# Splitting a PSUM copy of the last layer between ScalarE and VectorE, with both engines' orders changed around it

**Profile.** One profiled execution on the slowest core, in us unless ns is written; L12 is line 12 of the kernel. 1 busy time (PEld: TensorE's weight loads), 2 busy tenths in 40 slices (PEclk: granted clock), 3 DMA queues, 4 the chain that ended last, 5 costly groups with the idle time before them and its releaser, 6 DMA issues.

```text
span 16433.2 us, 765019 instructions
## 1 busy us (share of the span) xinstructions
PE 14761.1 (90%) x346258; PEld 9084.1 (55%) x346258; DVE 11756.3 (72%) x12554; ACT 8705.5 (53%) x10416; POOL 143.8 (1%) x155
## 2 busy tenths in 40 slices
PE   9889799989997899998998898999989899899988
PEld 9855455534443555555555555555555555555555
DVE  5578455556666677777777777777777777777777
ACT  1111111169997555555565555555555555555555
POOL 0011000000000000000000000000000000000000
PEclk9899899999998999999999999999999999999999
DMA  6599677767775111111111111111111111111111
GB/s 209 182 314 364 156 173 175 171 134 157 155 154 128 30 42 41 39 42 38 41 39 42 38 42 38 42 38 42 38 42 39 41 38 42 40 41 42 38 42 36
DMA packets 1566913, 1457.12 MB, mean 89 GB/s; under 512 B 639076, under 2 KB 1509044, under 8 KB 1553588
## 3 DMA queue, kind: packets, MB, share of 16 engines
q1 hardware_dynamic: 1528628, 1269.99, 32.0%
q0 software_dynamic: 35072, 138.42, 2.4%
HBM read 867.04 MB, written 541.08 MB: 86 GB/s over the span
## 4 chain that ended last, share of the span: by engine, by line
PE 50%; ACT 8%; issue 8%; DVE 2%; ACTq 0%; DMA 0%; DVEq 0%; SPq 0%
PE l_ps_conv L1553 30%; PE l_ps_x L1540 9%; ACT l_grid L1715 5%; PE l_ps_y L1530 3%; PE l_ps_conv L1564 3%; PE l_ps_conv L1570 2%; PE l_ps_x L1511 2%; ACT l_spectrum L1696 1%; ACT l_gated L1745 1%; DVE l_x_res L1862 1%; DVE l_acc L1846 1%; PE l_ps_x L1530 1%; DVE l_wide L1827 0%; PE l_ps_y L1540 0%; PE l_ps_x L1522 0%
## 5 line engine op out<-in xcount | busy, mean ns | idle before, releaser
L1846 DVE SCALAR_TENSOR_TENSOR l_acc<-l_grid,l_w_dw,l_acc 128x1024 f32<-128x1024 f32 x4096 | 5231.2, 1282 | 91.7
L1553 PE MATMUL l_ps_conv<-l_grid,l_diag 32*32 32x512 f32 x147456 | 5070.7, 599 | 124.6 <-issue 66.1
L1553 PEld LDWEIGHTS l_ps_conv<-l_grid,l_diag 32*32 32x32 f32 x147456 | 2990.3, 103 | 2037.1 <-issue 998.6
L1827 DVE TENSOR_TENSOR l_wide<-l_wide,l_gain 128x1536 f32<-128x1536 f32 x1024 | 1753.7, 1753 | 835.6 <-ACT l_wide L1706 817.0
L1540 PE MATMUL l_ps_x<-l_to_pixel,l_wide 64*64 64x64 f32 x81920 | 1602.0, 222 | 727.1 <-ACT l_grid L1715 498.6
L1540 PEld LDWEIGHTS l_ps_x<-l_to_pixel,l_wide 64*64 64x64 f32 x81920 | 1414.4, 135 | 1459.4 <-issue 1449.6
L1715 ACT ACTIVATE l_grid<-l_ps_x 128x512 f32<-128x512 f32 x2560 | 1518.1, 652 | 927.6 <-PE l_ps_x L1540 921.7
L1745 ACT ACTIVATE l_gated<-l_ps_conv 128x512 f32<-128x512 f32 x1024 | 556.0, 595 | 2326.7 <-PE l_ps_conv L1553 2242.7
L1172 PE MATMUL dw_ps<-dw_padded,dw_band 64*64 64x512 f32 x14336 | 1586.9, 594 | 130.4 <-DVE dw_gate L1230 60.1
L1530 PE MATMUL l_ps_y<-l_w_in,l_spectrum 64*128 64x384 f32 x7168 | 1631.8, 529 | 26.4 <-ACT l_grid L1715 12.8
L851 PE MATMUL dil_ps<-dil_normed,dil_taps 64*32 64x512 f32 (+1 forms) x25200 | 1535.6, 596 | 112.1 <-ACT dil_normed L824 96.9
(11 more groups left out here) (134 smaller groups left out, 13902.5 us busy)
## 6 DMA issues: line engine op xcount, KB each, us to landing
fwd_x<-in_x SPq DMA_DIRECT2D x128, 1024.0 KB, 7.6
inv_x<-in_x SPq DMA_DIRECT2D x128, 1024.0 KB, 13.8
x<-inv_x POOLq DMA_DIRECT2D x128, 1024.0 KB, 9.2
dw_x<-x SPq DMA_DIRECT2D x512, 256.0 KB, 5.1
l_x_in<-x SPq DMA_DIRECT2D x512, 256.0 KB, 5.0
l_x_res<-x SPq DMA_DIRECT2D x512, 256.0 KB
out_y<-l_x_res SPq DMA_DIRECT2D x512, 256.0 KB, 3.6
x<-dw_x SPq DMA_DIRECT2D x384, 224.0 KB
```

Source lines behind the costliest of these rows:

```text
L1553: last = nc.tensor.matmul(ps_conv[jp, g, :, :], diag[gp, ct, t, :], grid[i][gp, ct, 2 * j + kh:2 * j + kh + 2, kw:kw + W], start=(t == 0), ...
L1827: last = nc.vector.tensor_tensor(wide[k][:, f, :, :], wide[k][:, f, :, :], gain[:, :].unsqueeze(1).broadcast_to([P, NJ, CIN]), ALU.mult)
L1846: nc.vector.scalar_tensor_tensor(acc[h][:, :, :], grid[i][:, PTS, h * HR + kh:h * HR + kh + HR, kw:kw + W], w_dw_s[:, PTS, t:t + 1], acc[h ...
```

**Old kernel.**

| what | before |
|---|---|
| median of 3 runs | 16447.11 us |
| time of the profiled execution | 16435.79 us |
| its span | 16433.2 us |
| TensorE busy, share of the span | 90% |
| VectorE busy | 72% |
| ScalarE busy | 53% |

**Task.**

```python
def _L3_conv_ref(x, w_in, w_dw, fft_filter, w_out):
    x = einsum('bchw,oc->bohw', x, w_in)                  # 64 -> 384 channels
    xp = 8x8 patches of x
    xp = irfft2(rfft2(xp) * fft_filter, s=(8, 8))         # a filter of each channel's patches
    x = back to the image
    x = 3x3 depthwise convolution, padding 1
    x1, x2 = split(x, 2, axis=1)
    x = gelu(x1) * x2
    return einsum('bchw,oc->bohw', x, w_out)              # 192 -> 64 channels
x = x + _L3_conv_ref(_gn(x), ...)
```

**Modification.**

`grid_copy` on ScalarE now copies bank 0 of each transform only. A new `lower_copy` on VectorE copies bank 1 and counts a semaphore of its own, for which TensorE waits beside the old one. In ScalarE's order the first gelu moves behind the second `grid_copy`, the second gelu behind `spectrum_copy` and the first `grid_copy` of the second half. In VectorE's order three copies stand ahead of the first gate, with a `tap` between each two of them, two ahead of the second gate and one behind it; one `tap` of each of two groups moves to a later place.

```diff
@@ -1348,6 +1348,8 @@
         wide_scaled = s.sem("wide_scaled")
         grid_done = s.sem("grid_done")
         grid_ready = s.sem("grid_ready")
+        lower_ready = s.sem("lower_ready")
+        may_copy = s.sem("may_copy")
         halo_ready = s.sem("halo_ready")
         conv_done = s.sem("conv_done")
         gelu_ready = s.sem("gelu_ready")
@@ -1596,6 +1598,7 @@
                     project(ps_y, 1, 0)
                     for ct in range(1, CTS):
                         pe.wait_ge(grid_ready, n * GRIDS + ct)
+                        pe.wait_ge(lower_ready, n * GRIDS + ct)
                         go()
                         invert(ps_x, 0, ct)
                         pe.wait_ge(wide_ready, n * WIDES + NJ + ct)
@@ -1605,6 +1608,7 @@
                     pe.wait_ge(normed_ready, m + 1)
                     if made:
                         pe.wait_ge(grid_ready, n * GRIDS + CTS)
+                        pe.wait_ge(lower_ready, n * GRIDS + CTS)
                     go()
                     turn()
                 if made:
@@ -1626,17 +1630,22 @@
                     invert(ps_y, 1, 0)
                     if begun:
                         pe.wait_ge(spectrum_ready, m + 1)
-                        go()
+                    else:
+                        pe.wait_ge(grid_ready, n * GRIDS + CTS)
+                        pe.wait_ge(lower_ready, n * GRIDS + CTS)
+                    go()
                     invert(ps_x, 1, 1)
                 if begun:
                     if made:
                         pe.wait_ge(grid_ready, n * GRIDS + CTS + 1)
+                        pe.wait_ge(lower_ready, n * GRIDS + CTS + 1)
                     else:
                         pe.wait_ge(spectrum_ready, m + 1)
                     go()
                     project(ps_y, 0, 0)
                 if made:
                     pe.wait_ge(grid_ready, n * GRIDS + CTS + 2)
+                    pe.wait_ge(lower_ready, n * GRIDS + CTS + 2)
                     go()
                     invert(ps_x, 1, 2)
                 if begun:
@@ -1653,6 +1662,7 @@
                 if begun:
                     if made:
                         pe.wait_ge(grid_ready, n * GRIDS + GRIDS)
+                        pe.wait_ge(lower_ready, n * GRIDS + GRIDS)
                         go()
                     project(ps_x, 0, 2)
                     pe.wait_ge(wide_ready, m * WIDES + 2)
@@ -1711,15 +1721,16 @@
                     act.wait_ge(chain, (n - NB + 1) * (2 * CHAIN))
                 act.wait_ge(grid_done, (n * GRIDS + k * CTS + ct + 1) * GRID_TILES)
                 nc.scalar.sem_inc(may_start, 1)
-                for p in range(2):
-                    last = nc.scalar.activation(patches(i, k, ct, p),
-                                                ps[:, p, :].rearrange("p (j r c) -> p j r c", r=PATCH, c=PATCH), ACT.Copy)
-                last.then_inc(grid_ready, 1)
+
+                nc.scalar.activation(patches(i, k, ct, 0),
+                                     ps[:, 0, :].rearrange("p (j r c) -> p j r c", r=PATCH, c=PATCH), ACT.Copy
+                                     ).then_inc(grid_ready, 1)
 
             def halo_copies(strip):
                 n, i = number(strip), strip[2]
                 before = (i - 1) % NB
                 act.wait_ge(grid_ready, (n + 1) * GRIDS)
+                act.wait_ge(lower_ready, (n + 1) * GRIDS)
                 nc.scalar.sem_inc(may_start, 1)
 
                 def rows(g, r):
@@ -1775,12 +1786,17 @@
                     normalise(begun)
                 if ended:
                     base(ended, 1)
+
+                if made:
+                    grid_copy(made, ps_x, 0, 0)
+                    wide_copy(made, ps_y, 1, 0)
+                    grid_copy(made, ps_x, 0, 1)
                 if conv:
                     gelu(conv, 0)
                 if made:
-                    for ct in range(CTS):
-                        grid_copy(made, ps_x, 0, ct)
-                        wide_copy(made, ps_y, 1, ct)
+                    wide_copy(made, ps_y, 1, 1)
+                    grid_copy(made, ps_x, 0, 2)
+                    wide_copy(made, ps_y, 1, 2)
                 if begun:
                     turn_copy(begun)
                 if made:
@@ -1790,11 +1806,13 @@
                     side_gelu(ended, 1)
                 if conv:
                     base(conv, 0)
-                    gelu(conv, 1)
                 if begun:
                     spectrum_copy(begun)
                 if made:
                     grid_copy(made, ps_y, 1, 0)
+                if conv:
+                    gelu(conv, 1)
+                if made:
                     grid_copy(made, ps_x, 1, 1)
                 if begun:
                     wide_copy(begun, ps_y, 0, 0)
@@ -1828,6 +1846,16 @@
                                                    gain[:, :].unsqueeze(1).broadcast_to([P, NJ, CIN]), ALU.mult)
                 last.then_inc(wide_scaled, 1)
 
+            def lower_copy(strip, ps, k, ct):
+                n, i = number(strip), strip[2]
+                if k + ct == 0 and not (isinstance(n, int) and n < NB):
+                    dve.wait_ge(chain, (n - NB + 1) * (2 * CHAIN))
+                dve.wait_ge(grid_done, (n * GRIDS + k * CTS + ct + 1) * GRID_TILES)
+                nc.vector.sem_inc(may_copy, 1)
+                nc.vector.tensor_copy(patches(i, k, ct, 1),
+                                      ps[:, 1, :].rearrange("p (j r c) -> p j r c", r=PATCH, c=PATCH)
+                                      ).then_inc(lower_ready, 1)
+
             def gate(strip, ct):
                 q, i = number(strip), strip[2]
                 for a in range(2):
@@ -1868,12 +1896,21 @@
                 if ended:
                     for t in range(5, CHAIN):
                         tap(ended, 0, t)
-                    for t in range(0, 2):
-                        tap(ended, 1, t)
+                    tap(ended, 1, 0)
+                if made:
+                    lower_copy(made, ps_x, 0, 0)
+                if ended:
+                    tap(ended, 1, 1)
+                if made:
+                    lower_copy(made, ps_x, 0, 1)
+                if ended:
+                    tap(ended, 1, 2)
+                if made:
+                    lower_copy(made, ps_x, 0, 2)
                 if conv:
                     gate(conv, 0)
                 if ended:
-                    for t in range(2, 7):
+                    for t in range(3, 7):
                         tap(ended, 1, t)
                 if made:
                     scale(made, 1)
@@ -1881,14 +1918,21 @@
                     tap(ended, 1, 7)
                     multiply(ended, 0)
                     multiply(ended, 1)
+                if made:
+                    lower_copy(made, ps_y, 1, 0)
+                    lower_copy(made, ps_x, 1, 1)
                 if conv:
                     gate(conv, 1)
-                    for t in range(0, 4):
+                if made:
+                    lower_copy(made, ps_x, 1, 2)
+                if conv:
+                    for t in range(0, 3):
                         tap(conv, 0, t)
                 if ended:
                     add_x(ended)
                 if conv:
-                    tap(conv, 0, 4)
+                    for t in range(3, 5):
+                        tap(conv, 0, t)
 
             steps(dve, step)
 
```

**Estimate beforehand.** TensorE was taken to set the pace in the last layer. Gains of 1.0 and 0.6 us, less 0.3 us for add_x, net 1.3 us a strip, times 256 strips 330 us: 16,120 us, range 15,950 to 16,330.

**Outcome.** The edit saved 1.5% of the run time.

The changed kernel takes 16207.95 us (median of 4 runs, 16195.57 to 16209.38) against 16447.88 us of the kernel before in the same comparison: a ratio of 0.9848, 95% interval 0.9833 to 0.9864. That is 240 us, or 0.94 us in each of the 256 strips, where 330 us were forecast. The span of the profiled execution falls from 16433.2 to 16207.5 us.

A forecast was written before the change was run, and what follows sets the result against it.

The forecast's parts named there:

- the move as a small cost: ScalarE's order: the second gelu delays the copy of the fifth transform by about as much as the first, about half a microsecond.
- The links: TensorE's waits between transforms: each 0.5 us shorter, three before the second taps, two behind, 2.5 us a strip at most.
- VectorE's copy: Copy of the other bank on VectorE: 0.68 us, taken from the gate; six copies add 4.1 us a strip.
- The first gelu between two copies: ScalarE's order: the first gelu, now between two copies, delays a projection by about half a microsecond.
- The addition of x: VectorE's room used up by three taps of 1.28 us: add_x may start 0.3 us late, and the next taps wait.
- the 0.6 us gained behind the second taps: Part of a strip behind the second taps, with two links: walking the new orders gives a gain of 0.6 us.
- The part ahead of the second taps: Part of a strip before the second taps, with three links: walking the new orders gives a gain of 1.0 us.
- a VectorE that sets the pace: VectorE as pace-setter, copies 1.2 us: strip grows about 1.3 us, to about 16,780 us; slower by over 0.2%: chance 0.09.

**Why the prediction was right, and its gain too large.**

The kernel was forecast to gain 1.3 us in each of 256 strips, 330 us, and to take 16,120 us, within 15,950 to 16,330. It gained 0.94 us a strip, 240 us, and took 16207.95 us. The mechanism was right, the gain was put about 40% too high.

The main cause is the shortened link between one transform and the next. TensorE waited 667 us of the last layer for PSUM banks to be emptied into the grid; with the two banks copied side by side by ScalarE (0.667 us) and VectorE (0.693 us) it waits 123 us. That the split is needed was shown by leaving it out: with all the new orders but both banks copied by ScalarE the kernel took 1.0011 times the time before (1.0002 to 1.0021).

But the split alone does not give the gain of 1.5% either. With the copies split and ScalarE's order as before, the ratio was 0.9942 (0.9926 to 0.9957). VectorE's three early copies push its taps and products back (the first product started 0.9 us before the frequency transform instead of 4.0 us). ScalarE's base copy comes only behind them, and the second gelu and then the spectrum copy queue up behind the base copy: TensorE's wait for the spectrum grew from 114 to 399 us. With the second gelu moved behind the spectrum copy and nothing else changed, 241 us of this wait and 192 us of the time went away. So next to the split this move is worth more than 1%, while all the new orders together are worth nothing without the split. The prediction had the move as a small cost (it delays a later copy); that it pays for what the split does to VectorE was not in it.

The terms, one by one:

- The links, each the pause in which a transform's two banks are emptied, were put at 0.5 us less each: three ahead of the second taps (1.5 us a strip) and two behind them (1.0 us), 2.5 us at most. The waits for these copies fell by 544 us, 2.1 us a strip: by 1.66 us ahead of the second taps (from 1.99 to 0.34) and by 0.50 us behind them (from 0.65 to 0.15).
- VectorE's copy was estimated at 0.68 us from a neighbouring operation that also reads a PSUM tile of that size; it takes 0.693 us. The Trainium skill, "VectorE: DVE Perf Modes", section "The TRN2 errata", has a VectorE instruction from PSUM at 120 cycles plus one for each element, where no faster mode applies, at 0.96 GHz; worked out, an estimate of 0.66 us for 512 elements. The trace has 5% more.
- The first gelu between two copies was said to delay a projection by half a microsecond. It is there, but smaller: 77 us more waiting for the wide copy, 0.30 us a strip. With that gelu back in front this wait vanished, 58 us came back in the waits for the spectrum and for the third copy, and the ratio was 0.9823 (0.981 to 0.9836) against 0.9848 (0.9833 to 0.9864) of the change.
- The addition of x was put 0.3 us late. From the start of the output to the next strip's taps a strip takes 0.27 us more (5.21 to 5.48 us, means over some 250 strips), and TensorE's wait for it grew by 109 us. With three quarters of the work of the three taps ahead of it left out, the wait fell by 113 us and the time by 104 us, so this cost was real and stood on the path.
- The step that was mis-sized is the 0.6 us gained behind the second taps. From the start of the frequency transform to the start of the output the mean went from 7.63 to 7.32 us, 0.31 us. Two links were counted there, and only one had a wait to lose: before the change TensorE waited 0.60 us a strip for the copies ahead of the last transform and 0.05 us for those ahead of a projection. Its longest remaining wait there, for the spectrum, is not shortened by the split (0.46 us a strip before, 0.51 us after).
- The part ahead of the second taps gained 0.85 us where 1.0 was forecast. More came from the links than the forecast had and less went to the gelu. Against this stands a term that was missing: gaps inside the transforms, in which TensorE waits for nothing on another engine, grew from 96 to 171 us, 0.29 us a strip, of which 0.24 us lie in this part. With both banks copied by ScalarE again, in the new orders, they were 84 us. Some 0.25 us a strip more of this part lie in shorter pauses and in TensorE's busy time, and no run tells what they come from.

The three parts, 0.85 and 0.31 less 0.27 us, make up 0.89 us a strip, close to the 226 us (0.88 us a strip) by which the span of the profiled execution fell. That 0.85 comes so near to 1.0 is in part luck, as errors of both signs met in it.

The strongest way for the time to end slower was a VectorE that sets the pace, with copies of 1.2 us. The copies were 0.693 us, so it did not come in that form. In a milder one it did: VectorE, busy for 78% of the program instead of 72% (87% instead of 76% from 8000 to 16000 us, in the last layer), now sets the start of the addition of x, and through its taps and products that of ScalarE's base copy. TensorE's waits for the addition of x (43.0 to 151.7 us) and for the spectrum (114.4 to 128.9 us) together took back 123 us.

**What to carry to other kernels.**

When a copy on the path is split between two engines, look next at what the helping engine does later, and at who waits for that: here its products came late, and the split was worth 0.6% with a gelu in the queue behind them and 1.8% with that gelu moved. Size the gain by the wait that is there to be removed at each place (one of five links had next to none), then take off what each engine, which runs its parts in their listed order, pushes back. A new order can be worth a per cent with the split although the orders gain nothing without it. Look also at gaps within a run of short matmuls that no engine explains: here they grew from 96 to 171 us when the waits between the runs shrank, for a reason that is argued below and not shown.

**What the runs showed of the hardware that was not expected.**

TensorE's gaps inside the transforms go with the arrival of its own instructions. The page's row of an instruction queue of the kernel after (packets, MB, share), and a gap in that kernel's timeline:

```profile
q8 instruction: 2733, 44.78, 1.2%
```

```profile
10006.88 0.74 PE L1542 MATMUL l_ps_x<-l_to_pixel,l_wide 64*64 64x64 f32 x34 [0.53 <-issue]
```

That this queue carries TensorE's instructions is read from two numbers: 44.78 MB are 65 bytes for each of TensorE's 692516 matmuls and weight loads, and its 2733 packets are the same in all six kernels, in which TensorE's work is the same and VectorE's is not. Of the 318 gaps of over 0.15 us in this kernel's transforms to pixels (last layer, from 5500 us), 90% ended 1.25 to 1.56 us after the end of the latest packet of the queue. At matmuls of the same transforms without a gap before them that age is mostly anywhere from 0.2 to 4.5 us, and 7% of them lie in that window. In the kernel before and in all four experiments 80 to 91% of the gaps lie in it, with the same median age of 1.39 to 1.40 us. A transform is 64 matmuls and 64 weight loads in 1.16 us, and the packets are of 16.4 KB (44.78 MB / 2733), 9.2 of them in a strip. That the gaps are waits for instructions, and that the pauses for the copies used to hide part of this delivery, is argued from these times and from the gaps' growth; no run here changed the delivery itself.

The Trainium skill, "Runtime: NRT & Kernel Launch", section "Instruction fetch mechanics", says that each engine's instructions are refilled in 16 KiB blocks and that crossing such a block is mostly hidden. The packets' size agrees. If the gaps are such crossings, "mostly" fits the last layer as a whole, with some 2350 packets (9.2 times 256) and 318 such gaps; within the transforms it fits less well: TensorE is in a transform to pixels 1.4 us after the end of 649 of the packets, and about half of these (323) have a gap ending 1.15 to 1.75 us after them.
